# Four reorderings in a decoder layer: transpose halves on other banks, and moves on ScalarE and VectorE

## The chip, the cores and the metric

The kernel runs on one core of one Trainium2 chip. The core has five engines that run side by side and meet only at semaphores: TensorE (matmuls; the profile shows them as PE, and the loads of their stationary operand as PEld), VectorE (DVE), ScalarE (ACT), GpSimd (POOL) and SyncE (SP), whose queue issues most DMAs. Each engine takes its instructions strictly in the order in which they are written. The metric is the device time of one execution in microseconds, the median over runs; lower is better.

## The reference, cut to what matters

Three blocks follow each other, each with a residual and a layer norm, for 16 batches of 256 tokens by 512 channels, in fp32:

```
x = layernorm(x + attention(x, Wq, bq, Wk, bk, Wv, bv, Wo, bo))   # 16 heads of 32, causal
x = layernorm(x + wkv(time_decay, time_first, k=x, v=ctx))        # recurrence over the tokens
x = layernorm(x + gated_attention(x, W_gate, W_qkv))              # one head's k and v per token

wkv, one token:   q = max(pp, u + k);  y = (e^(pp-q) aa + e^(u+k-q) v) / (e^(pp-q) bb + e^(u+k-q))
gated:            idx = argmax(softmax(x @ W_gate.T));  k, v = k[idx], v[idx] * gate[idx]
                  y = softmax(causal(q @ k.T / sqrt(32))) @ v    # 16 query heads share k and v
```

## The kernel before

Every fp32 product is made of three matmuls of operands split into a high and a low part (`products`, L476 to L489: L486 is high by high, L487 and L488 the two mixed ones). ScalarE writes the high part from the PSUM bank (an ACTIVATE copy), VectorE then writes the low part as the difference of bank and high part, and that frees the bank.

The eight PSUM banks are fixed by name: `pp` and `pw` take projections and transposes of x, `sq0/1` the scores whose row maxima are wanted, `sk0/1` the transposed scores for the exponentials, `po` the attention outputs, `pt` small transposes. `pt` has two users that take turns: the transposed row maxima of a group of four heads (`max_a`, `max_f`, TensorE L548), and the transposed attention output of a group (`out_transpose`, TensorE L613).

Batches are pipelined three deep. Pass `t` of the loop (`iteration(t)`, t = 1 to 15, on every engine a list of calls written out by hand) holds the first attention of batch t, the second half of the wkv recurrence of batch r = t-1, and the gated attention of batch b = t-2; its end holds the projections of batch t+1 and the first half of the recurrence of batch t. The third part is there in passes 2 to 15, so 14 times. After the loop `ending()` finishes batches 14 and 15. Order on an engine is the order of these calls; waits are semaphore counts inside them.

The places that the change and the prediction touch, in the order of a pass:

- `x2_transpose(b)` (TensorE, L633 to L645) turns the normalised x of batch b, two channel halves of four 128x128 transposes (L621), one into `pp`, one into `pw`. The `pp` half waits for `pa_free` (ScalarE's copy of the value projection of batch t out of `pp`), the `pw` half for `w_free` (VectorE has read the recurrence's keys out of `pw`, `recurrence_start`, L1586). ScalarE's `x2_split_hi` (L1363) and VectorE's `x2_split_lo` (L1626) empty them.
- `project_f(b, PF_Q)` (TensorE) is the first query projection from these halves, into `pp`. It starts once half 0 is out of `pp`, and waits for half 1 only at its third channel chunk:

```python
if job == PF_Q:
    def each(c):
        if c == HC:
            pe.wait_ge(u_free, U_JOBS * b + U_X2 + 1)
```

- `max_a(t, g)` (TensorE) transposes the row maxima of group g into `pt`. It waits on two counts: the maxima (VectorE L1529) and `a_free`, that is, all earlier users of `pt` have been read. With `A_M = (0, 1, 3, 5)` and `A_OT = (2, 4, 6, 7)`, `max_a(t, 2)` needs three readers done, the last of them `out_lo(t, 0)`; `max_a(t, 3)` needs five, the last of them `out_lo(t, 1)`.
- `out_hi(t, g)` (ScalarE, L1188) and `out_lo(t, g)` (VectorE, L1650) read the transposed output of group g from `pt`; the second increments `a_free`.
- `divide(r, c)` (VectorE, L1605) is the reciprocal of the recurrence's denominator for channel chunk c; `quotient` on GpSimd and `y_transpose` on TensorE use it.
- `exps_a(t, g, i)` (ScalarE, L1163) are the exponentials of score tile i of group g.
- `pick_value(chf, b, c)` (VectorE, L1698, L1701, L1710) selects each token's value head out of the projection of token chunk c.
- `scores_sq` (TensorE): tile n of the scores (n = 3g + i) goes to bank `sq[n % 2]`, and waits until the maxima of tile n-2 have been taken (`pe.wait_ge(s_max, TILES * b + n - 1)`). So `sq_f(b, 1, 2)`, tile 5, waits for the maxima of tile 3, which `maxima_f(b, 1, 0, 1)` takes.

Of the kernel before, what the change touches and what calls it, by code (L numbers as in the profile page):

```python
# [47 lines left out]
def build(nc, x_d, xT_d, ctxT_d, weights_d, gate_d, ch_bias_d, row_bias_d, decay_d, first_d, out_d):  # L48
# [18 lines left out]
    with ctx:  # L67
# [176 lines left out]
        def x_of(b):  # L244
            return x_bufs[b % 3]
# [228 lines left out]
        def _(pe):  # L474
# [157 lines left out]

            def x2_transpose(b):  # L633
                pe.wait_ge(x2_ready, b + 1)
                pe.wait_ge(pa_free, values_done(min(b + 2, NB)))
                wait(pe, pf_free, PF_JOBS * b)
                turn_half(pp, x_of(b), 0).then_inc(pf_job, 1)

                if b < LAST - 1:
                    pe.wait_ge(w_free, W_JOBS * (b + 1) + W_X1J + 2)  # L640
                elif b == LAST - 1:
                    pe.wait_ge(w_free, W_JOBS * (b + 1) + W_X1J + 1)
                else:
                    pe.wait_ge(w_free, W_JOBS * (b + 1))
                turn_half(pw, x_of(b), 1).then_inc(u_job, 1)  # L645

            def y_transpose(b, half):

# [80 lines left out]

            def project_f(b, job, middle=None):  # L730

                each = None
                if job == PF_Q:

                    def each(c):
                        if c == HC:
                            pe.wait_ge(u_free, U_JOBS * b + U_X2 + 1)
                weight_split(b, W_FQ if job < PF_K else W_FK if job < PF_V else W_FV)
                bank = bank_f(b, job)
                if bank is pw and job == PF_K + 1:  # L740
                    pe.wait_ge(u_free, U_JOBS * (b + 1))
                    if b == LAST - 1:
                        pe.wait_ge(w_free, W_JOBS * (b + 1) + W_YJ + 1)
                else:
                    if bank is pw and job == PF_V + 1 and not is_last(b):
                        pe.wait_ge(w_free, W_JOBS * (b + 2))
                    two = job > PF_Q if is_last(b) else job == PF_V if b == LAST - 1 else job >= PF_V
                    pe.wait_ge(pf_free, PF_JOBS * b + (job - 1 if two else job))
                if job < PF_K:
                    mm = channels_out(bank, W_FQ, job - PF_Q, middle, each=each)  # L750
                elif job < PF_V:
                    mm = tokens_out(bank, W_FK, job - PF_K, middle=middle)
                else:
                    mm = tokens_out(bank, W_FV, job - PF_V, middle=middle)
                mm.then_inc(pf_job, 1)
# [392 lines left out]
        def _(act):  # L1148
# [130 lines left out]
            def iteration(t, last=False):  # L1279
                r, b = t - 1, t - 2  # L1280
                f = b >= 0

                if b >= 1:
                    row_hi_a(t, 0, f_mrow[NG - 1], 32 * b)
                else:
                    row_hi_a(t, 0, a_mrow[NG - 1], 32 * t)
                value_out(t, 1)
                if f:
                    x2_split_hi(b)
                exps_a(t, 0, 0, 1)  # L1290
                exps_a(t, 0, 2)
                row_hi_a(t, 1)
                carry_exps(r, 2)
                now_exps(r, 2)
                copy_a(t, 0)
                carry_exps(r, 3)
                now_exps(r, 3)
                if f:
                    fq_hi(b, 0)
                exps_a(t, 1, 0, 1)  # L1300
                exps_a(t, 1, 2)
                out_hi(t, 0)
                if b >= 1:
                    third_norm(b - 1, x_of(b - 1))
                copy_a(t, 1)
                row_hi_a(t, 2)
                if f:
                    fq_hi(b, 1)
                exps_a(t, 2, 0, 1)
                out_hi(t, 1)  # L1310
                exps_a(t, 2, 2)
                row_hi_a(t, 3)
                if f:
                    gate_sums(b)
                copy_a(t, 2)
                exps_a(t, 3, 0, 1)
                out_hi(t, 2)
                exps_a(t, 3, 2)
                copy_a(t, 3)
                out_hi(t, 3)  # L1320
                if f:
                    row_hi_f(b, 0, a_mrow[NG - 1], 32 * (t + 1))
                if not last:
                    x_split_hi(t + 1)
                if f:
                    exps_f(b, 0, 0, 1)
                    row_hi_f(b, 1)
                    exps_f(b, 0, 2)
                    copy_f(b, 0)
                if last:  # L1330
                    return
                if f:
                    exps_f(b, 1, 0, 1)
                    exps_f(b, 1, 2)
                qk_hi(t + 1, PA_Q)
                if f:
                    row_hi_f(b, 2)
                    copy_f(b, 1)
                carry_exps(t, 0)
                carry_exps(t, 1)  # L1340
                if f:
                    exps_f(b, 2, 0, 1)
                qk_hi(t + 1, PA_Q + 1)
                if f:
                    exps_f(b, 2, 2)
                    row_hi_f(b, 3)
                    copy_f(b, 2)
                now_exps(t, 0)
                now_exps(t, 1)
                qk_hi(t + 1, PA_K)  # L1350
                if f:
                    exps_f(b, 3, 0, 1)
                qk_hi(t + 1, PA_K + 1)
                if f:
                    exps_f(b, 3, 2)
                    copy_f(b, 3)
                value_out(t + 1, 0)

            def x2_split_hi(b):
                for half, s_job, count, bank in ((0, pf_job, PF_JOBS * b + PF_X2 + 1, pp),  # L1360
                                                 (1, u_job, U_JOBS * b + U_X2 + 1, pw)):
                    act.wait_ge(s_job, count)
                    A.activation(xt_hi[:, HC * half:HC * (half + 1), :].rearrange("p c t -> p (c t)"), bank[:],  # L1363
                                 ACT.Copy).then_inc(x2_hi, 1)
# [147 lines left out]
        def _(dve):  # L1512
# [109 lines left out]
            def x2_split_lo(b, half):  # L1622
                dve.wait_ge(x2_hi, 2 * b + half + 1)
                part = slice(HC * half, HC * (half + 1))
                bank, s_free = ((pp, pf_free), (pw, u_free))[half]
                V.tensor_tensor(xt_lo[:, part, :].rearrange("p c t -> p (c t)"), bank[:],  # L1626
                                xt_hi[:, part, :].rearrange("p c t -> p (c t)").bitcast(f32), ALU.subtract)\
                    .then_inc(s_free, 1)
# [101 lines left out]
            def iteration(t, last=False):  # L1730
# [26 lines left out]
                normalise_a(cha, t, 0)  # L1757
                maxima_a(t, 2, 2)
                sums(r, 3)
                out_lo(t, 0)  # L1760
                divide(r, 2)
                if f:
                    gate_out(b)
                rows_a(t, 2)
# [24 lines left out]
                if f:  # L1789
                    maxima_f(b, 0, 2)  # L1790
                    pick_value(chf, b, 0)
                    rows_f(b, 0)
                    maxima_f(b, 1, 0, 1)
                    pick_value(chf, b, 1)
                    assert chf.n == F_LINK_PICKED + 1
                first_residual(t, 0, x_t)
                if f:
                    maxima_f(b, 1, 2)
# [403 lines left out]
```

## Time and profile before

| | |
|---|---|
| Time, median of 3 runs | 1460.46 us (1459.87 to 1461.47) |
| The profiled execution | 1461.47 us, its span 1459.7 us |
| TensorE matmul busy, weight loads busy | 1388.7 us (95%), 1111.4 us (76%) |
| VectorE, ScalarE, GpSimd busy | 1086.5 us (74%), 649.4 us (44%), 380.3 us (26%) |
| Mean granted clock of TensorE | 0.987 of 2.4 GHz |
| DMA | 119.50 MB, mean 82 GB/s |
| Chain that ended last | PE 76%, SP's queue 5%, DVE 4%, ACT 2% |

Busy shares are averages over the whole span. The loop's 14 full passes lie between about 166 and 1320 us and are alike; the opening and the ending are looser. A row of the time line gives the start, the duration, the engine, the line of the kernel, what is written from what, and in brackets how long the engine had been idle before it, and what released it. Durations of neighbouring rows on an engine overlap by about 0.1 us, since an instruction starts while the one before it drains; the distance from one start to the next is what an instruction costs the engine.

### The profile page before, as it was taken

To read this page: it belongs to the slowest core of one execution; us is meant where nothing else is said; L and a number is where in the kernel's file an instruction comes from. 1 tells how busy PE (TensorE), PEld (TensorE's weight loads), DVE (VectorE), ACT (ScalarE), POOL (GpSimd) and SP (SyncE) were. 2 spreads that over 40 slices of the span, in tenths; PEclk is the share of its full clock that TensorE was granted. 3 is DMA by queue.
4 is the path that set the end of the run, shared out by engine and by line. 5 is a ranking of instruction groups with operands and counts; after the bars stand their busy time and mean duration, and the time that the engine had idled before them with its cause. 6 is when DMAs were issued, how large, how long until landed. Compare 5 with 4: busy or idle time off the path is not lost.

```text
span 1459.7 us, 26609 instructions
## 1 busy us (share of the span) xinstructions
PE 1388.7 (95%) x9908; PEld 1111.4 (76%) x9908; DVE 1086.5 (74%) x2258; ACT 649.4 (44%) x1459; POOL 380.3 (26%) x520
## 2 busy tenths in 40 slices
PE   7787999999999999999999999999999999999796
PEld 6575778878787787878788778877877877786563
DVE  5366777787787777788777788877878877779663
ACT  3543525455453544535353454535345453545123
POOL 1235322232232223213223221322322132223100
PEclk9999999999999999999999999999999999999897
DMA  5531423314143332414333240433324043331110
GB/s 173 176 91 41 95 81 84 99 42 116 43 96 95 85 99 52 114 34 110 81 85 101 63 112 24 109 81 85 99 58 115 27 106 84 85 84 46 30 44 30
DMA packets 63199, 119.50 MB, mean 82 GB/s; under 512 B 14304, under 2 KB 32736, under 8 KB 63072
## 3 DMA queue, kind: packets, MB, share of 16 engines
q1 hardware_dynamic: 60128, 112.03, 30.5%
q10 hardware_dynamic: 2944, 5.77, 1.2%
q8 instruction: 80, 1.31, 0.4%
q14 instruction: 47, 0.39, 0.1%
HBM read 32.81 MB, written 8.39 MB: 28 GB/s over the span
## 4 chain that ended last, share of the span: by engine, by line
PE 76%; SPq 5%; DVE 4%; ACT 2%; issue 1%; DMA 1%; POOL 0%; ACTq 0%; POOLq 0%; DVEq 0%
PE pp L486 8%; PE pp L488 8%; PE pp L487 8%; PE po L591 8%; PE pw L486 5%; PE pw L488 5%; PE pw L487 5%; SPq L318 4%; PE sk L511 4%; PE sq L511 3%; PE sq L532 3%; PE po L595 3%; PE po L605 3%; PE sq L526 3%; PE sk L564 3%; PE sk L574 2%
## 5 line engine op out<-in xcount | busy, mean ns | idle before, releaser
L1529 DVE TENSOR_REDUCE neg_max<-sq 128x2 f32<-128x512 f32 (+1 forms) x384 | 252.3, 684 | 115.1 <-PE sq L511 113.8
L1163 ACT ACTIVATE prob<-sk 128x512 f32<-128x512 f32 x384 | 215.8, 597 | 230.1 <-PE sk L511 225.3
L486 PE MATMUL pp<-xt_hi,w_hi 128*128 128x256 f32 x616 | 188.9, 307 | 11.7 <-DVE w_lo L1516 7.4
L488 PE MATMUL pp<-xt_hi,w_lo 128*128 128x256 f32 x616 | 175.6, 285 | 0.0
L487 PE MATMUL pp<-xt_lo,w_hi 128*128 128x256 f32 x616 | 175.5, 285 | 0.0
L1174 ACT ACTIVATE o_ch<-po 128x512 f32<-128x512 f32 x128 | 76.4, 597 | 159.1 <-PE po L595 157.6
L2050 POOL TENSOR_TENSOR w_ev<-w_e,w_val 128x256 f32<-128x256 f32 x64 | 46.1, 720 | 353.2 <-ACT w_e L1220 320.0
L486 PEld LDWEIGHTS pp<-xt_hi,w_hi 128*128 128x128 f32 x616 | 119.9, 195 | 13.9 <-issue 10.3
L511 PE MATMUL sk<-mask_kq,ident_b 128*128 128x256 bf16 (+1 forms) x384 | 124.1, 323 | 0.0
L511 PE MATMUL sq<-mask_qk,ident_b 128*128 128x256 bf16 (+1 forms) x384 | 123.7, 322 | 0.0
L487 PEld LDWEIGHTS pp<-xt_lo,w_hi 128*128 128x128 f32 x616 | 119.5, 194 | 0.3
L488 PEld LDWEIGHTS pp<-xt_hi,w_lo 128*128 128x128 f32 x616 | 118.9, 193 | 0.0
L1605 DVE RECIPROCAL w_key<-w_key 128x256 f32<-128x256 f32 x64 | 111.4, 1741 | 0.0
L1553 DVE RECIPROCAL o_rec<-po 128x8 f32<-128x8 f32 x128 | 25.9, 202 | 113.9 <-PE po L605 113.3
L1196 ACT ACTIVATE max_rows<-pt 8x128 fp32r<-8x128 f32 x128 | 33.4, 261 | 152.6 <-PE pt L548 150.9
L486 PE MATMUL pp<-w_hi,xt_hi 128*128 128x512 f32 x200 | 90.3, 452 | 1.0 <-DVE picked L1698 1.0
L486 PE MATMUL pw<-w_hi,xt_hi 128*128 128x512 f32 x180 | 82.4, 458 | 4.1 <-DVE x L1611 3.6
L2034 POOL TENSOR_TENSOR x<-x,bo_row 128x512 f32<-128x512 f32 x32 | 40.4, 1286 | 166.1 <-DMA x<-in_x 166.1
L591 PE MATMUL po<-prob,v_f 128*33 128x256 f32 x512 | 80.7, 393 | 2.7 <-ACT prob L1163 2.5
L564 PE MATMUL sk<-q_stack,kf_stack 98*128 98x512 f32 x192 | 80.4, 458 | 1.9 <-ACT prob L1163 1.1
L591 PE MATMUL po<-prob,v_a 128*33 128x256 f32 x512 | 79.2, 387 | 1.7 <-ACT prob L1163 1.5
L605 PE MATMUL po<-ident,o_ch 128*128 128x128 f32 x512 | 77.3, 273 | 2.1 <-ACT o_ch L1174 2.1
(203 smaller groups left out, 3667.4 us busy)
## 6 DMA issues: line engine op xcount, KB each, us to landing
q_stack<-q_hi SPq DMA_DIRECT2D x256, 128.0 KB, 2.4
q_stack<-q_lo SPq DMA_DIRECT2D x128, 128.0 KB, 2.4
k_stack<-k_hi SPq DMA_DIRECT2D x128, 128.0 KB, 2.3
x_raw<-in_xT SPq DMA_DIRECT2D x16, 512.0 KB, 3.8
k_stack<-k_lo SPq DMA_DIRECT2D x64, 128.0 KB, 2.3
x<-in_x SPq DMA_DIRECT2D x16, 512.0 KB, 4.5
w_val<-in_ctxT SPq DMA_DIRECT2D x64, 128.0 KB, 2.1
out_y<-x SPq DMA_DIRECT2D x13, 512.0 KB, 2.9
```

The costliest lines, as they stand in the source:

```text
L318: sp.dma_start(dst[lo:lo + HD, HG * g:HG * (g + 1), :].bitcast(f32), src[HD * g:HD * (g + 1), :, :].bitcast(f32)).then_inc(s, 16)
L486: T.matmul(out, lh, rh, start=(c == 0), stop=False, skip_group_check=True)
L487: T.matmul(out, lh, rl, start=False, stop=False, skip_group_check=True)
L488: mm = T.matmul(out, ll, rh, start=False, stop=(c == CC - 1), skip_group_check=True)
L511: return T.matmul(out, ident_b[:], tile[:].unsqueeze(1).to_broadcast([P, heads, P]), start=False, stop=True, skip_group_check=True)
L564: T.matmul(out[:].rearrange("p (h q) -> p h q", h=heads), key(h, lo, P, rows), q_stack[0:rows, h:h + heads, q], start=True, stop=False, sk ...
L591: T.matmul(po[VW * j:VW * j + HD + 1, at:at + S], value(0, HG * g + k), prob0[:, k, :], start=True, stop=False, skip_group_check=True)
L605: mm = T.transpose(po[:, at:at + P], o_ch[:, pair, P * c:P * (c + 1)], ident[:])
L1163: A.activation(dst, sk[n % 2][:], ACT.Exp, scale=SCALE).then_inc(s_exp, 1)
L1174: A.activation(o_ch[:].rearrange("p h q -> p (h q)"), po[:], ACT.Copy).then_inc(s_och, 1)
L1529: V.tensor_reduce(dst, src, AX.X, ALU.max, negate=True).then_inc(s_max, 1)
L1605: V.reciprocal(key, key).then_inc(w_rec, 1)
```

## The change

It has four parts, all orders of existing work; no instruction is added or removed on any engine, and SP's list stays as it is.

1. `x2_transpose`: the halves trade banks. Half 0 now goes to `pw` and is turned first, half 1 goes to `pp` second. ScalarE's and VectorE's split follow (half 0 from `pw`, half 1 from `pp`). `project_f(b, PF_Q)` waits for both halves before its first matmul: for `u_free` by a plain wait, and for `pf_free`, which now means that half 1 has left `pp`. The optional per-chunk callback of this projection is gone.
2. ScalarE: `exps_a(t, 2, 2)` stands before `out_hi(t, 1)`.
3. VectorE: `divide(r, 2)` stands before `out_lo(t, 0)`.
4. VectorE: `pick_value(chf, b, 1)` stands before `maxima_f(b, 1, 0, 1)`.

```diff
@@ x2_transpose (TensorE)
                 pe.wait_ge(x2_ready, b + 1)
-                pe.wait_ge(pa_free, values_done(min(b + 2, NB)))
-                wait(pe, pf_free, PF_JOBS * b)
-                turn_half(pp, x_of(b), 0).then_inc(pf_job, 1)
 
                 if b < LAST - 1:
                     pe.wait_ge(w_free, W_JOBS * (b + 1) + W_X1J + 2)
...
-                turn_half(pw, x_of(b), 1).then_inc(u_job, 1)
+                turn_half(pw, x_of(b), 0).then_inc(u_job, 1)
+
+                pe.wait_ge(pa_free, values_done(min(b + 2, NB)))
+                wait(pe, pf_free, PF_JOBS * b)
+                turn_half(pp, x_of(b), 1).then_inc(pf_job, 1)
@@ project_f (TensorE)
-                each = None
                 if job == PF_Q:
 
-                    def each(c):
-                        if c == HC:
-                            pe.wait_ge(u_free, U_JOBS * b + U_X2 + 1)
+                    pe.wait_ge(u_free, U_JOBS * b + U_X2 + 1)
...
-                    mm = channels_out(bank, W_FQ, job - PF_Q, middle, each=each)
+                    mm = channels_out(bank, W_FQ, job - PF_Q, middle)
@@ iteration (ScalarE)
                 exps_a(t, 2, 0, 1)
+                exps_a(t, 2, 2)
                 out_hi(t, 1)
-                exps_a(t, 2, 2)
@@ x2_split_hi (ScalarE)
-                for half, s_job, count, bank in ((0, pf_job, PF_JOBS * b + PF_X2 + 1, pp),
-                                                 (1, u_job, U_JOBS * b + U_X2 + 1, pw)):
+                for half, s_job, count, bank in ((0, u_job, U_JOBS * b + U_X2 + 1, pw),
+                                                 (1, pf_job, PF_JOBS * b + PF_X2 + 1, pp)):
@@ x2_split_lo (VectorE)
-                bank, s_free = ((pp, pf_free), (pw, u_free))[half]
+                bank, s_free = ((pw, u_free), (pp, pf_free))[half]
@@ iteration (VectorE)
                 sums(r, 3)
+                divide(r, 2)
                 out_lo(t, 0)
-                divide(r, 2)
...
                     rows_f(b, 0)
-                    maxima_f(b, 1, 0, 1)
                     pick_value(chf, b, 1)
                     assert chf.n == F_LINK_PICKED + 1
+                    maxima_f(b, 1, 0, 1)
```

On VectorE in pass 2, after the second scan of the recurrence (L1599 before, L1597 now, `w_max`), before the change:

```order
L1599 SCALAR_TENSOR_TENSOR w_max<-w_e,w_ev 128x256
L1650 SCALAR_TENSOR_TENSOR k_lo<-pt,ch_bias,k_hi 128x256
L1605 RECIPROCAL w_key<-w_key 128x256
L1672 COPY logit_t<-pw 16x256
L1534 TENSOR_TENSOR max_rows<-pt,max_rows 8x128
```

and with it:

```order
L1597 SCALAR_TENSOR_TENSOR w_max<-w_e,w_ev 128x256
L1603 RECIPROCAL w_key<-w_key 128x256
L1648 SCALAR_TENSOR_TENSOR k_lo<-pt,ch_bias,k_hi 128x256
L1670 COPY logit_t<-pw 16x256
L1532 TENSOR_TENSOR max_rows<-pt,max_rows 8x128
```

The reading of `pt` (`k_lo`, that is `out_lo(t, 0)`) has moved behind the reciprocal.

On VectorE in pass 2, at the picking of the values (`picked`, `v_sel`, `v_f`) and the maxima of the gated scores (`neg_max`), before the change:

```order
L1534 TENSOR_TENSOR max_rows<-pt,max_rows 8x128
L1529 TENSOR_REDUCE neg_max<-sq 128x4
L1529 TENSOR_REDUCE neg_max<-sq 128x2
L1698 TENSOR_TENSOR picked<-pw,g_ind 128x512
L1701 TENSOR_REDUCE v_sel<-picked 128x32
L1710 TENSOR_SCALAR v_f<-v_sel,g_val 128x32
L1664 TENSOR_TENSOR x<-pp,x 128x512
```

and with it:

```order
L1532 TENSOR_TENSOR max_rows<-pt,max_rows 8x128
L1696 TENSOR_TENSOR picked<-pw,g_ind 128x512
L1699 TENSOR_REDUCE v_sel<-picked 128x32
L1708 TENSOR_SCALAR v_f<-v_sel,g_val 128x32
L1527 TENSOR_REDUCE neg_max<-sq 128x4
L1527 TENSOR_REDUCE neg_max<-sq 128x2
L1662 TENSOR_TENSOR x<-pp,x 128x512
```

Three instructions of the pick now stand ahead of the two reductions.

On TensorE in pass 2, the first matmuls of the PF_Q projection behind the transposed maxima of group 1, with the semaphores on which they wait, before the change:

```order
L548 MATMUL pt<-ident,neg_max 8x128 [waits a_free,a_max]
L486 MATMUL pp<-xt_hi,w_hi 128x256 [waits pf_free,w_split_late]
L487 MATMUL pp<-xt_lo,w_hi 128x256
L488 MATMUL pp<-xt_hi,w_lo 128x256
L486 MATMUL pp<-xt_hi,w_hi 128x256
L487 MATMUL pp<-xt_lo,w_hi 128x256
L488 MATMUL pp<-xt_hi,w_lo 128x256
L486 MATMUL pp<-xt_hi,w_hi 128x256 [waits u_free]
```

and with it:

```order
L548 MATMUL pt<-ident,neg_max 8x128 [waits a_free,a_max]
L486 MATMUL pp<-xt_hi,w_hi 128x256 [waits pf_free,w_split_late,u_free]
L487 MATMUL pp<-xt_lo,w_hi 128x256
L488 MATMUL pp<-xt_hi,w_lo 128x256
L486 MATMUL pp<-xt_hi,w_hi 128x256
L487 MATMUL pp<-xt_lo,w_hi 128x256
L488 MATMUL pp<-xt_hi,w_lo 128x256
L486 MATMUL pp<-xt_hi,w_hi 128x256
```

The wait for the other half has moved six matmuls up, and `pf_free` now stands for half 1.

## Rows read from the trace of the kernel before

**Rows 1.** Busy time of stretches: us, PE, PEld, DVE, ACT, POOL, clock, DMA, GB/s

```profile
335.30:419.70 84.40, 84.20 (x614) 67.87 (x612) 66.53 (x140) 39.47 (x89) 22.49 (x31) 1.00 0.34 83
...
130.00:165.00 35.00, 28.31 (x176) 23.41 (x174) 22.92 (x48) 9.83 (x24) 16.87 (x19) 1.00 0.30 70
...
1345.00:1360.00 15.00, 11.40 (x54) 8.56 (x53) 11.63 (x22) 3.51 (x10) 6.98 (x8) 0.78 0.47 107
```

**Rows 2.** Time line of PEld: start, duration, line, operands, idle before and releaser

```profile
336.40 0.30 PEld L569 LDWEIGHTS sk<-q_stack,k_stack 98*128 98x128 f32 x2 [0.21 <-issue]
...
417.34 0.08 PEld L548 LDWEIGHTS pt<-ident,neg_max 128*8 128x8 f32 x1 [0.52 <-DVE neg_max L1529]
```

**Rows 3.** Time line, pass 4, from the x2 transposes to the PF_Q projection

```profile
334.77 0.48 DVE L1586 SCALAR_TENSOR_TENSOR w_d<-pw,decay,w_max 128x255 f32<-128x255 f32 x1
...
335.39 0.60 PE L621 MATMUL pp<-ident,x 128*128 128x128 f32 x4
...
338.40 0.68 DVE L1626 TENSOR_TENSOR xt_lo<-pw,xt_hi 128x512 fp32r<-128x512 f32 x1
...
338.57 0.36 PE L486 MATMUL pp<-xt_hi,w_hi 128*128 128x256 f32 x1
```

**Rows 4.** Time line of the ending, the same projection waiting for VectorE

```profile
1330.66 0.69 DVE L1626 TENSOR_TENSOR xt_lo<-pp,xt_hi 128x512 fp32r<-128x512 f32 x1
...
1331.40 0.38 PE L486 MATMUL pp<-xt_hi,w_hi 128*128 128x256 f32 x1 [0.17 <-DVE xt_lo L1626]
```

**Rows 5.** Time line, pass 4, around `out_lo(t, 0)` and `max_a(t, 2)`

```profile
345.76 0.74 POOL L2059 TENSOR_TENSOR w_key<-w_e,w_d 128x256 f32<-128x256 f32 x1 [1.21 <-DVE w_max L1599]
...
349.06 0.45 DVE L1650 SCALAR_TENSOR_TENSOR k_lo<-pt,ch_bias,k_hi 128x256 fp32r<-128x256 f32 x1
349.44 1.74 DVE L1605 RECIPROCAL w_key<-w_key 128x256 f32<-128x256 f32 x1
...
349.79 0.27 PE L548 MATMUL pt<-ident,neg_max 128*8 128x128 f32 x1
...
351.10 0.35 DVE L1672 COPY logit_t<-pw 16x256 f32<-16x256 f32 x1
```

**Rows 6.** Time line, pass 4, around `out_hi(t, 1)` and `max_a(t, 3)`

```profile
356.06 0.49 ACT L1188 ACTIVATE k_hi<-pt,ch_bias 128x256 fp32r<-128x256 f32 x1
...
356.25 0.39 PE L511 MATMUL sk<-mask_kq,ident_b 128*128 128x512 bf16 x1
...
356.68 0.60 ACT L1163 ACTIVATE prob<-sk 128x512 f32<-128x512 f32 x1
...
356.74 0.47 DVE L1650 SCALAR_TENSOR_TENSOR k_lo<-pt,ch_bias,k_hi 128x256 fp32r<-128x256 f32 x1
...
357.88 0.27 PE L548 MATMUL pt<-ident,neg_max 128*8 128x128 f32 x1
```

**Rows 7.** Time line, pass 4, around the pick and `sq_f(b, 1, 2)`; last, from the ending

```profile
377.73 1.27 DVE L1529 TENSOR_REDUCE neg_max<-sq 128x4 f32<-128x512 f32 x2
...
378.92 0.67 DVE L1698 TENSOR_TENSOR picked<-pw,g_ind 128x512 f32<-128x512 f32 x1
...
379.86 0.40 PE L532 MATMUL sq<-kf_stack,q_stack 96*128 96x256 f32 x2
...
381.03 0.69 DVE L1664 TENSOR_TENSOR x<-pp,x 128x512 f32<-128x512 f32 x1
...
384.43 0.15 PEld L591 LDWEIGHTS po<-prob,v_f 128*33 128x33 f32 x4 [0.36 <-issue]
...
1368.93 0.51 PE L532 MATMUL sq<-kf_stack,q_stack 96*128 96x256 f32 x2 [1.03 <-DVE neg_max L1529]
```

**Rows 8.** Time line of pass 1, around `out_lo(1, 0)`, `max_a(1, 2)`, `max_a(1, 3)`

```profile
114.01 0.45 DVE L1650 SCALAR_TENSOR_TENSOR k_lo<-pt,ch_bias,k_hi 128x256 fp32r<-128x256 f32 x1
...
114.61 0.27 PE L548 MATMUL pt<-ident,neg_max 128*8 128x128 f32 x1 [0.68 <-DVE k_lo L1650]
...
120.88 0.27 PE L548 MATMUL pt<-ident,neg_max 128*8 128x128 f32 x1
```

## The prediction, made before the run

> **What bounds the kernel now.** I first read the busy times of one pass of the loop, the first row of [rows 1]. In the 84.4 us from one pair of x2 transposes to the next, TensorE has matmuls in flight for 84.2 us at the full 2.4 GHz (clock 1.00), VectorE works 66.5, ScalarE 39.5, GpSimd 22.5. Then I read the time line of TensorE's weight loads for the waits inside such a pass. The largest is 0.52 us, ahead of the transposed maxima of the next batch's group 0; the one ahead of `sk_a(t, 0)` is 0.21 [rows 2]. Both are round trips that TensorE starts itself: it produces a score tile, VectorE takes its maxima, TensorE goes on. Such a wait moves along when TensorE is late; it does not shrink. So in the loop TensorE is the bound, nothing runs ahead of it that could give time back, and an order that frees nothing for TensorE can gain next to nothing. The question for each part is whether TensorE now meets a wait that it passed before, and by how much.
>
> A semaphore from VectorE reaches TensorE 0.05 us after the recorded end: `xt_lo` ends at 1330.66 + 0.69 = 1331.35, the projection that waits for it starts at 1331.40 [rows 4]. I use 0.05 throughout. All rows are of pass 4; the same instructions stand in each of the 14 passes with a third part (2 to 15).
>
> **Part 1, the halves trade banks.** For TensorE's transposes nothing changes: the first pair must now wait for the recurrence's keys, read by 334.77 + 0.48 = 335.25, so it can go from 335.30, and it went at 335.39 [rows 3]. No gain, no loss; what there was to win is bounded by the 0.21 of rows 2 behind them, and I take 0. The projection behind them is another matter. It started at 338.57, while VectorE worked on the second half from 338.40 to 339.08 [rows 3]; the six matmuls of chunks 0 and 1 covered that. Now the first matmul overwrites the bank that holds the second half, so it waits until 339.08 + 0.05 = 339.13: 0.56 us. VectorE cannot do this half earlier, since it has the maxima of tile (1, 2) ahead of it, and these come from TensorE. Bounds: 0 if VectorE were 0.5 us earlier, 0.68 for a whole `xt_lo` between; I take 0.56.
>
> **Part 3, the reciprocal ahead of `out_lo(t, 0)`.** This is the largest. `out_lo(t, 0)` ran from 349.06 to 349.51, 0.28 us before TensorE's `max_a(t, 2)` at 349.79, which needs `pt` [rows 5]. So that much was the whole slack. The reciprocal costs VectorE 351.10 - 349.44 = 1.66 us from start to next start, and its input from GpSimd is there at 345.76 + 0.74 = 346.50, so it starts at once. With it first, `out_lo` runs from 349.06 + 1.66 = 350.72 to 351.17, and `max_a(t, 2)` starts at 351.22 instead of 349.79: 1.43 us. Queued behind it on TensorE is the whole second query projection; ScalarE's high part of the maxima, VectorE's low part and SP's two small DMAs come later by less than TensorE itself, so they add no second wait. GpSimd gets its quotient 0.4 us sooner, and nobody stood waiting for it. Bounds: below, 0, if `pt` were not shared, which the counts in the code exclude; above, the full 1.66.
>
> **Part 2, `exps_a(t, 2, 2)` ahead of `out_hi(t, 1)`.** The exponentials wait for their scores until 356.25 + 0.39 = 356.64 and started at 356.68 anyway [rows 6], so they gain nothing. `out_hi`, which used the gap at 356.06, must now come after them: 0.5 us later than 356.68 (its 0.60 less the overlap of 0.1), at 357.18, to 357.67. VectorE's `out_lo(t, 1)`, before at 356.74 to 357.21, runs from 357.71 to 358.18, and `max_a(t, 3)` starts at 358.23 instead of 357.88: 0.35 us. VectorE's gating chain is pushed back by 1 us too; its users on TensorE come over 3 us later, so I count it at nothing, and at up to 0.5 us if that cover were gone.
>
> **Part 4, the pick ahead of the maxima.** The two reductions started at 377.73, one every 0.60 us, so tile 3 was done at 378.4, and `sq_f(b, 1, 2)` on TensorE took its bank at 379.86 [rows 7]: 1.4 us of slack. The pick costs 381.03 - 378.92 = 2.11 us [rows 7] (its three instructions wait for each other). The reductions now start at 377.73 + 2.11 = 379.84, tile 3 is done at 380.53, TensorE goes at 380.58: 0.72 us. A score matmul that starts after a wait also shows its weight load: 0.51 us against 0.40 for the same one without a wait [rows 7], 0.11 more. Together 0.83, less a few hundredths where the next wait on the maxima is met: 0.80. Bounds: 0.61 (2.11 less the slack of 1.4, less 0.1) and 0.83. The picked values are free earlier, but nobody waited for them.
>
> **Pass 1 and the ending.** In pass 1, which has no third part, parts 2 and 3 act alone. There `max_a(1, 2)` already waits for `out_lo` (0.68 at 114.61) [rows 8], and comes 1.6 us later; the DMA of its rows, for which TensorE waits next, takes back some of it: I take 1.2. `max_a(1, 3)` at 120.88 [rows 8] moves by about 1.0, as `out_hi` has to wait for the exponentials. In the ending part 1 acts twice: I count one 0.56 and let the other fall into a wait for the low part of the queries. Sum 2.8, bounds 0.5 and 3.5.
>
> **The sum.** 0.56 + 1.43 + 0.35 + 0.80 = 3.14 us a pass, times 14 = 44.0, plus 2.8 = 46.8. The four add up, since each lies at another place of the pass, and behind each VectorE stands idle waiting for TensorE before the next place, so no lateness of VectorE is carried over and none covers another. The profiled execution took 1461.47 us (span 1459.7 plus 1.8 around it), which gives 1508.3; the median of the runs lies 1.0 lower, so I forecast 1507.3 us, slower by 3.2%.
>
> **The rivals.**
>
> *The waits overlap with what is there (partial absorption).* Only waits that TensorE has now can be taken back. If the 0.52 and 0.21 of rows 2 and a half of the smallest new one (0.35) were taken back, a pass would cost 3.14 - 0.73 - 0.18 = 2.23 us more, and the kernel 1460.5 + 14 x 2.23 + 2 = 1494. For it: 0.21 depends partly on SP's queue. Against: 0.52 is a round trip. Chance 0.12.
>
> The Trainium skill (Perfetto Trace Analysis, section Identifying the Most-Contended Engine) says that matmul busy time tells little of TensorE's headroom, and that the busy share of weight loads is the better measure. Here that share is 67.87 of 84.40, or 80%, against 99.8% for the matmuls [rows 1]. By that rule a fifth of a pass, 17 us, would be headroom, and 3.1 us of waits could vanish in it: 1460.5, no change. I give this 0.02. The time line speaks against it: a wait can only vanish in a wait, and the largest of a pass is 0.52 us [rows 2].
>
> *The lateness spreads.* Each delay also moves requests in SP's queue and GpSimd's work, and a stall begets another one at `sk_a(t, 0)` or `sk_a(t, 3)`: one more 0.5 us in most passes, 1507 + 14 x 0.5 = 1514. For it: the DMA chain ahead of `sk_a(t, 0)` is tight (0.21 already). Against: the added waits lie elsewhere, and give DMAs more time. Chance 0.10.
>
> *The clock falls.* In the ending, where TensorE waits often, the granted clock averages 0.78 over 15 us [rows 1], a part of it at 1.2 GHz; that costs 0.22 x 15 = 3.3 us. One such fall in each pass would cost 46 us more: 1553. Against: between 130 and 165 us TensorE is busy only 28.31 of 35 us, 81%, and keeps 1.00 [rows 1]; the changed pass would be busy 84.2 of 87.5, 96%. Chance 0.02. The Trainium skill (TensorE: Matmul & The Clock Gate, Part 1) says that the gate goes by how busy the array has lately been; by that rule and the row of 81% the loop keeps its clock.
>
> *Faster.* The one wait that the change could shorten is the 0.36 us ahead of `values_f(b, 0)` at 384.43 [rows 7], which needs the picked values: the pick ends 1.2 us sooner. If that wait went, and the slacks of parts 1 to 3 were misread, it would be 14 x 0.36 = 5.0 less: 1455.4. It decides only if the pick is what ended last there, and it was done by 381.03, 3.4 us before. Chance 0.02.
>
> **How the numbers follow.** Forecast 0.72, absorption 0.12, spreading 0.10, clock 0.02, no change 0.02, faster 0.02. The forecast's own range is 1499 to 1515: with parts 1 and 2 at half (0.28 and 0.17 instead of 0.56 and 0.35) and 0.5 outside the loop it is 1460.5 + 14 x 2.68 + 0.5 = 1499, with the upper bounds of all terms (0.68, 1.66, 0.5, 0.83, and 3.5 outside) 1460.5 + 14 x 3.67 + 3.5 = 1515. To leave out no more than 2 in 10 I take 1493 to 1514. A difference of 0.2%, 2.9 us, is about what can be told from no change. Faster 0.02, the same 0.02, slower 0.96.
>
> **What would show it right or wrong.** In the time line after, TensorE should show in each of passes 2 to 15 four new waits, all released by VectorE: about 0.6 us ahead of the first matmul of PF_Q (released by `xt_lo`), 1.4 to 1.6 ahead of the maxima transpose of group 2 and 0.4 to 0.6 ahead of that of group 3 (both by `k_lo`), and 0.8 ahead of the score tile 5 of batch b (by `neg_max`). The distance between pairs of x2 transposes should be 87.6 us instead of 84.4, TensorE's busy time unchanged, its clock 1.00. A missing wait at `max_a(t, 2)` would refute part 3 and take 20 us off; a distance of 87.6 with a total that differs by more than 6 us would put the error into pass 1 or the ending; a clock below 1.00 in the loop would make the clock rival right.

## The result, and the profile after

The changed kernel takes 1509.69 us (median of four runs, 1508.84 to 1512.72); the kernel before took 1460.91 beside it. The ratio is 1.0338, with a 95% interval of 1.0321 to 1.0356: slower by 3.4%, where 1507.3 us had been forecast. The profiled execution took 1509.66 us, its span 1507.8.

The busy times of pass 4, from one `pp` half of the x2 transposes to the next (columns as in [rows 1]), and the page's group of the score matmuls of the gated attention (busy and mean, then the idle time ahead of them), after:

```profile
344.13:432.12 87.99, 84.91 (x615) 68.04 (x613) 68.13 (x140) 39.48 (x89) 22.39 (x31) 1.00 0.32 79
...
L532 PE MATMUL sq<-kf_stack,q_stack 96*128 96x256 f32 x256 | 68.6, 350 | 14.7 <-DVE neg_max L1527 14.7
```

Beside the first row of [rows 1] the pass is 3.6 us longer with the same work and the same clock; TensorE's matmuls are in flight for 0.7 us more, so nearly all of the rest is waiting. The second row has what the score matmuls of the gated attention wait, 14.7 us, where this group waited 3.5 us before, all of it in the ending. The new part is part 4's: 0.82 us in each of passes 2 to 14 and 0.56 in pass 15, as the time line shows.

The time line of pass 4 after shows four new waits on TensorE (the first answers to [rows 3]); the last two rows are the old wait of [rows 2], still 0.52 (the other old one, ahead of `sk_a(t, 0)`, is still there too, with 0.18 for 0.21):

```profile
346.78 0.68 DVE L1624 TENSOR_TENSOR xt_lo<-pp,xt_hi 128x512 fp32r<-128x512 f32 x1
347.57 0.19 PEld L486 LDWEIGHTS pp<-xt_hi,w_hi 128*128 128x128 f32 x1 [0.58 <-issue]
347.61 0.36 PE L486 MATMUL pp<-xt_hi,w_hi 128*128 128x256 f32 x1 [0.41 <-DVE xt_lo L1624]
...
358.07 1.72 DVE L1603 RECIPROCAL w_key<-w_key 128x256 f32<-128x256 f32 x1
359.71 0.38 DVE L1648 SCALAR_TENSOR_TENSOR k_lo<-pt,ch_bias,k_hi 128x256 fp32r<-128x256 f32 x1
360.21 0.08 PEld L548 LDWEIGHTS pt<-ident,neg_max 128*8 128x8 f32 x1 [1.60 <-issue]
...
368.12 0.48 DVE L1648 SCALAR_TENSOR_TENSOR k_lo<-pt,ch_bias,k_hi 128x256 fp32r<-128x256 f32 x1 [0.86 <-ACT k_hi L1186]
368.72 0.08 PEld L548 LDWEIGHTS pt<-ident,neg_max 128*8 128x8 f32 x1 [0.69 <-issue]
...
386.29 0.68 DVE L1696 TENSOR_TENSOR picked<-pp,g_ind 128x512 f32<-128x512 f32 x1
...
388.12 0.24 DVE L1708 TENSOR_SCALAR v_f<-v_sel,g_val 128x32 f32<-128x32 f32 x1
388.48 2.41 POOL L2037 TENSOR_TENSOR xt_lo<-x_raw,xt_hi 128x1024 fp32r<-128x1024 f32 x1 [10.80 <-ACT xt_hi L1231]
388.60 0.67 DVE L1696 TENSOR_TENSOR picked<-pw,g_ind 128x512 f32<-128x512 f32 x1
...
389.30 1.12 DVE L1699 TENSOR_REDUCE v_sel<-picked 128x32 f32<-128x512 f32 x1
...
390.46 0.48 DVE L1708 TENSOR_SCALAR v_f<-v_sel,g_val 128x32 f32<-128x32 f32 x1
390.97 1.29 DVE L1527 TENSOR_REDUCE neg_max<-sq 128x4 f32<-128x512 f32 x2
391.71 0.30 PEld L532 LDWEIGHTS sq<-kf_stack,q_stack 96*128 96x128 f32 x2 [1.24 <-DVE neg_max L1527]
391.71 0.51 PE L532 MATMUL sq<-kf_stack,q_stack 96*128 96x256 f32 x2 [0.82 <-DVE neg_max L1527]
...
428.51 0.69 DVE L1527 TENSOR_REDUCE neg_max<-sq 128x2 f32<-128x512 f32 x1 [0.57 <-PE sq L511]
429.26 0.08 PEld L548 LDWEIGHTS pt<-ident,neg_max 128*8 128x8 f32 x1 [0.52 <-DVE neg_max L1527]
```

Read from top to bottom: TensorE waits 0.58 us at PF_Q, until `xt_lo` has left `pp`. It waits 1.60 at `max_a(t, 2)`, since `out_lo` (the row `k_lo<-pt`) comes only behind the reciprocal; in [rows 5] it started at 349.06 and kept nobody waiting. It waits 0.69 at `max_a(t, 3)`, behind `k_hi` and `k_lo` that come after the exponentials [rows 6]. And 1.24 at `sq_f(b, 1, 2)`, since the maxima come behind the pick. These waits are idle time of the weight loads, which is not the same as what the matmuls lose: laying the matmuls of pass 4 of both traces side by side, TensorE falls back by 0.64, 1.43, 0.44 and 1.09 us at the four places, and gains 0.05 at the next wait for maxima (3.55 of the 3.6).

Where the 48.1 us between the two spans are, by the distances between the pairs of x2 transposes on TensorE's time line:

```
                                   before      after       difference
start of the first pair            165.8       167.0        +1.2
13 distances, pass 2 on            1104.6      1149.1       +44.5  (3.42 each)
   of these, undisturbed ones       84.46       88.08        +3.62
14th distance (no project_a)        58.9        62.3        +3.4
15th distance (ending)              45.25       43.7        -1.6
from there to the end               85.1        85.7        +0.6
```

The 15th is shorter since TensorE's clock did not fall there: 15 us at that place have 0.78 in [rows 1], and after:

```profile
1393.00:1408.00 15.00, 11.85 (x73) 8.94 (x71) 12.73 (x26) 5.04 (x14) 7.11 (x9) 1.00 0.47 107
```

Over all profiles of this document, this distance is 43.5 to 43.7 in the three whose clock keeps 1.00 in it (after, e6, e11), and 44.3 to 45.7 in the others, where the clock averages 0.92 to 0.96. The start of the first pair lies between 163.5 and 167.7. So the outside of the loop scatters by 2 to 4 us between single profiles, and I read small differences from the distances in the loop.

### The profile page after: what moved, and what is told of

It reads as the page before. It is cut to its first block, busy times and chain, and to the rows that moved or that the text cites. A ratio compares the mean times of both kernels' runs of the same rounds, so it can differ in the third digit from the quotient of the medians.

```text
span 1507.8 us, 26652 instructions
## 1 busy us (share of the span) xinstructions
PE 1397.5 (93%) x9908; PEld 1112.9 (74%) x9908; DVE 1095.7 (73%) x2258; ACT 650.5 (43%) x1459; POOL 378.6 (25%) x520
## 4 chain that ended last, share of the span: by engine, by line
PE 63%; DVE 19%; issue 3%; SPq 2%; ACT 2%; DMA 1%; POOL 0%; ACTq 0%; POOLq 0%; DVEq 0%
PE po L591 7%; PE pp L486 6%; PE pp L488 6%; PE pp L487 6%; DVE neg_max L1527 5%; PE pw L486 4%; PE pw L488 4%; PE pw L487 4%; PE sk L564 3%; PE sq L532 3%; PE sk L511 3%; PE po L595 3%; PE po L605 3%; PE sq L511 3%; PE sq L526 2%
## 5 line engine op out<-in xcount | busy, mean ns | idle before, releaser
L532 PE MATMUL sq<-kf_stack,q_stack 96*128 96x256 f32 x256 | 68.6, 350 | 14.7 <-DVE neg_max L1527 14.7
```

Of the source, the lines that this page charges most:

```text
L532: T.matmul(out[:, S * k:S * (k + 1)], q_stack[0:3 * HD, h, P:S], key(h, 0, S, 3 * HD), start=(k == 0), stop=False, skip_group_check=True)
```

## The experiments

Each row of this table is a kernel of its own, from the kernel before with one edit (the last two from the changed kernel). "Distance" is that between pairs of x2 transposes in an undisturbed pass; before 84.46, after 88.08.

```
kernel              median us   ratio to before, 95%         distance
e1_banks            1467.06     1.0047 [1.0031, 1.0063]      85.14
e2_upfront          1469.69     1.0053 [1.0035, 1.0071]      85.08
e3_exps             1468.41     1.0045 [1.0030, 1.0060]      84.90
e4_divide           1482.98     1.0149 [1.0116, 1.0183]      85.90
e5_pick             1476.24     1.0115 [1.0101, 1.0129]      85.52
e6_pick_between     1461.27     1.0010 [1.0000, 1.0021]      84.49
e7_pick_pool        1470.35     1.0075 [1.0060, 1.0090]      85.30
e8_firstmax         1460.49     1.0002 [0.9991, 1.0014]      84.48
e9_sp_order         1455.53     0.9963 [0.9950, 0.9977]      84.31
e12_ctx_later       1457.07     0.9967 [0.9956, 0.9979]      84.31
e10_wait_order      1507.26     one run                      87.84
e11_without_divide  1488.44     1.0190 [1.0175, 1.0206]      86.59
```

**Part 1 alone, and its plain wait alone.** The first kernel has the whole of part 1. The second leaves the banks as before and has only this:

```diff
-                    def each(c):
-                        if c == HC:
-                            pe.wait_ge(u_free, U_JOBS * b + U_X2 + 1)
+                    pe.wait_ge(u_free, U_JOBS * b + U_X2 + 1)
```

> The kernel before with part 1 alone (halves trade banks, query projection waits for both). Theory A (each part adds its own wait on TensorE, and the waits add up): 0.61 us a pass as read from the changed kernel's trace (0.57 idle ahead of PF_Q), times 14 = 8.5, plus about 1 in the ending: 1460.9 + 9.5 = 1470.4. Rival B (the parts act on each other; alone, a wait is taken back by the DMA waits of the late passes): under 5 us, 1465 or less.

> The kernel before with only the plain wait: PF_Q waits for half 1 before its first matmul, banks and order of the halves as before. Theory A: the cost of part 1 is this wait and the bank trade itself costs nothing, so the time is that of part 1 alone, within 1.5 us: about 1470. Rival C (the trade of banks costs, by the later release of pp): clearly less than part 1 alone, 1462 to 1466.

Measured +0.68 and +0.62 us in an undisturbed pass (a quiet one, from here on; the late ones, from pass 10 on, have waits for DMAs besides). The trade of banks frees nothing for TensorE; all but the difference of 0.06 is that six matmuls no longer stand between TensorE and the second half. Over the 13 distances the two kernels are only 6.9 and 7.0 us longer, where 13 quiet passes would make 8.8 and 8.1: the late passes, which had waits before, take back 1 to 2 us. For part 1 alone that is 2 of the 3 us by which its time stays below what was expected; the rest stays open. The medians of the two kernels, 2.6 us apart, have intervals that overlap. In the second kernel TensorE starts sooner behind VectorE: here VectorE's result came at 339.61 + 0.68 = 340.29 and TensorE started 0.05 later, where after it was 0.11 (346.78 + 0.68 = 347.46 to 347.57 above). That led to the experiment on the order of waits.

```profile
339.61 0.68 DVE L1624 TENSOR_TENSOR xt_lo<-pw,xt_hi 128x512 fp32r<-128x512 f32 x1
340.34 0.19 PEld L486 LDWEIGHTS pp<-xt_hi,w_hi 128*128 128x128 f32 x1 [0.51 <-DVE xt_lo L1624]
```

**Part 2 alone.**

```diff
                 exps_a(t, 2, 0, 1)
+                exps_a(t, 2, 2)
                 out_hi(t, 1)
-                exps_a(t, 2, 2)
```

> The kernel before with part 2 alone (exponentials of tile 2 ahead of out_hi of group 1). Theory A: the changed kernel's trace shows TensorE 0.44 us later after the maxima transpose of group 3, times 14 = 6.2, plus 1 in pass 1: 1468.1. Rival B: in company with part 3 it cost 0.44, alone VectorE has slack there and it costs under 0.2 a pass: 1463 or less.

Measured +0.44, with a wait of 0.69 at `max_a(t, 3)` and no other new one.

**Part 3 alone, and the change without it.**

```diff
+                divide(r, 2)
                 out_lo(t, 0)
-                divide(r, 2)
```

> The kernel before with part 3 alone (reciprocal ahead of out_lo of group 0). Theory A: 1.43 us a pass, times 14 = 20.0, plus 1.2 in pass 1: 1482. Rival B: 10 us or less, because the waits at the maxima transposes of groups 2 and 3 share their cause, and part 2 had made VectorE late: 1471 or less.

> The changed kernel with part 3 undone (reciprocal behind out_lo again), parts 1, 2 and 4 as changed. Theory A (waits add up and none covers another): the pass falls from 88.08 to 88.08 - 1.44 = 86.64 us and the time by 21, to 1489. Rival B (other parts take over part of the wait once this one is gone): 1493 or more.

Measured +1.44 alone, and 88.08 - 86.59 = 1.49 as a part of the whole. The largest part costs nearly the same in both surroundings, so nothing covers it, and it covers nothing of the others.

**Part 4: alone, at a better place, and with GpSimd kept away.**

```diff
@@ e5_pick
-                    maxima_f(b, 1, 0, 1)
                     pick_value(chf, b, 1)
+                    maxima_f(b, 1, 0, 1)
@@ e6_pick_between
-                    maxima_f(b, 1, 0, 1)
+                    maxima_f(b, 1, 0)
                     pick_value(chf, b, 1)
+                    maxima_f(b, 1, 1)
@@ e7_pick_pool: as e5_pick, and on GpSimd ahead of x_split_lo(t + 1)
+                if b >= 0:
+                    wait_links_f(pool, b, F_LINK_PICKED + 1)
```

> The kernel before with part 4 alone (pick of the second value half ahead of two maxima). Theory A: TensorE 1.04 us later a pass (1.09 at score tile 5, less 0.05 at the next maxima), times 14 = 14.6: 1475.5, with v_f of the second half taking 0.48 us instead of 0.24 in each pass. Rival B (parts interact): 8 us or less.

> The kernel before with the pick between the two maxima: tile 3, then the pick, then tile 4. Theory A: TensorE waits only for tile 3 there, and this is done at the old time, so the 0.8 to 1.0 us wait does not appear and the time is that of before within 1.5 us: 1461. Rival D (it is the place of the pick, as VectorE's work or its use of the memory port ahead of score tiles, not the order against tile 3): most of the 14.6 us of the pick ahead of both maxima stays, 1470 or more.

> Part 4 alone as in the other run, and GpSimd's low part of the next input (2.4 us, from 388.5 in the changed kernel's trace) waits until the pick is over. Theory A with a shared port: v_f of the second half takes 0.24 again instead of 0.48, the wait at score tile 5 shrinks by 0.24 a pass, the time is 3.4 us under part 4 alone. Rival E (the longer v_f has another cause, such as the semaphore wait behind it): no difference from part 4 alone, or slower, since GpSimd comes later to the next projection's operand.

Part 4 alone costs 1.05 us a pass. In e6 the pick stands one reduction later, behind the maxima of tile 3, and costs nothing: the distance is 84.49 with no new wait. So what cost was not the pick as such, but that the maxima of tile 3 stood behind it; tile 4 is asked for later.

In e7 GpSimd's `xt_lo`, 2.4 us long, starts only when the second pick is done. Of e7, pass 4:

```profile
382.21 0.24 DVE L1710 TENSOR_SCALAR v_f<-v_sel,g_val 128x32 f32<-128x32 f32 x1
382.49 1.29 DVE L1529 TENSOR_REDUCE neg_max<-sq 128x4 f32<-128x512 f32 x2
382.53 2.38 POOL L2039 TENSOR_TENSOR xt_lo<-x_raw,xt_hi 128x1024 fp32r<-128x1024 f32 x1 [13.29 <-DVE v_f L1710]
383.23 0.30 PEld L532 LDWEIGHTS sq<-kf_stack,q_stack 96*128 96x128 f32 x2 [1.00 <-DVE neg_max L1529]
```

`v_f` is back at 0.24 us, TensorE's wait at 1.00 instead of 1.25, and the distance is shorter by 0.22. The lost 0.24 was GpSimd's doing. (The median fell by 5.9 us where 3.4 had been expected. The 13 distances fell by 2.7 and the profiled executions by 2.6; no trace shows the rest.) In the trace after, the stretched `v_f` ends at 390.46 + 0.48 = 390.94, just 0.05 behind GpSimd's `xt_lo` (388.48 + 2.41 = 390.89). It is so in all 13 passes in which they meet (0.03 to 0.05). Two other instructions show the same: one of 32 elements that usually takes 0.19 us, and one of 256 elements, first free and then held, with more left to do behind GpSimd's end. Of after, pass 4:

```profile
375.16 2.52 POOL L2032 TENSOR_TENSOR x<-x,bo_row 128x512 f32<-128x512 f32 x2 [8.16 <-DMA x<-in_x]
375.20 1.29 DVE L1704 TENSOR_TENSOR k<-k_sel,k 128x32 fp32r<-128x32 f32 x1
...
409.87 0.43 DVE L1715 TENSOR_TENSOR x<-x,o_tok 128x256 f32<-128x256 f32 x1
...
417.78 0.74 POOL L2060 TENSOR_TENSOR w_ev<-w_max,w_ev 128x256 f32<-128x256 f32 x1
417.88 0.92 DVE L1715 TENSOR_TENSOR x<-x,o_tok 128x256 f32<-128x256 f32 x1
```

The first ends at 376.49, 0.05 us after the first of GpSimd's two instructions of that row (376.44), and took nearly seven times as long as alone. The last ends at 418.80, 0.28 us after GpSimd's 418.52. Sharing at a lower speed does not fit: the end follows GpSimd's end by 0.04 to 0.05 us for 32 elements, whether the overlap is 0.43 or 1.24 us. So VectorE was held, and not slowed. The trace of before has the 0.92 too, in 13 passes. The Trainium skill (SBUF — State Buffer, section SBUF: two separate sides) says this of a VectorE instruction in a 2-port perf mode or with two SBUF inputs, and a GpSimd instruction that reads SBUF: whichever starts first holds the shared ports for its whole instruction. The traces agree for `x<-x,o_tok` and `k<-k_sel,k`, which have two SBUF inputs, and for `v_f`, which reads one tile and one number per partition; no run shows by which of the two conditions `v_f` is held. Not held up are `picked` (388.60, 0.67 as without GpSimd), which has one input in PSUM, and the reduction `v_sel` (389.30, 1.12 us where others take 1.03 to 1.10), which reads one SBUF tile and lies wholly inside GpSimd's instruction.

**The order of two waits.** In `max_transpose` TensorE waits for the maxima first and for `pt` second. This kernel is the changed one with the two exchanged:

```diff
-                pe.wait_ge(s_max, count)
                 wait(pe, s_before, before)
+                pe.wait_ge(s_max, count)
```

> The changed kernel with the two semaphore waits ahead of each maxima transpose in the other order (a_free first, the maxima second). In the changed kernel TensorE starts 0.12 us after out_lo's end where that wait comes last in the list, and 0.05 after a reduction's end. Theory H (the lag belongs to the place of a wait in the list: a late semaphore that is waited for by an instruction of its own is seen sooner than the one that the weight load carries, or the reverse): the lags trade places, 0.05 behind out_lo and 0.12 behind neg_max. Rival I (it belongs to the instruction that releases): 0.12 and 0.05 as before.

```profile
359.48 0.38 DVE L1648 SCALAR_TENSOR_TENSOR k_lo<-pt,ch_bias,k_hi 128x256 fp32r<-128x256 f32 x1
359.91 0.08 PEld L548 LDWEIGHTS pt<-ident,neg_max 128*8 128x8 f32 x1 [1.54 <-DVE k_lo L1648]
...
367.80 0.48 DVE L1648 SCALAR_TENSOR_TENSOR k_lo<-pt,ch_bias,k_hi 128x256 fp32r<-128x256 f32 x1 [0.85 <-ACT k_hi L1186]
368.34 0.08 PEld L548 LDWEIGHTS pt<-ident,neg_max 128*8 128x8 f32 x1 [0.61 <-DVE k_lo L1648]
...
428.13 0.69 DVE L1527 TENSOR_REDUCE neg_max<-sq 128x2 f32<-128x512 f32 x1 [0.57 <-PE sq L511]
428.93 0.08 PEld L548 LDWEIGHTS pt<-ident,neg_max 128*8 128x8 f32 x1 [0.58 <-issue]
```

The lags have traded places. From the end of `k_lo` to TensorE's start it is now 0.05 and 0.06 us (359.86 to 359.91, 368.28 to 368.34), after it was 0.12 (360.09 to 360.21, 368.60 to 368.72). From the end of `neg_max` it is now 0.11 (428.82 to 428.93), after it was 0.06 (429.20 to 429.26). So a wait written second in this list costs about 0.06 us more when it is the late one. Two lags gained and one lost make 0.07 us; the distance fell by 0.24, and where the rest comes from stays open.

**Does the 0.52 us wait of [rows 2] hold time that can be had?** Here the last score tile of group 0 stands one channel chunk of the projection earlier in TensorE's list, so that its maxima are ready when they are asked for:

```diff
-                project_a(t, PA_V + 1, {1: lambda: sq_a(t, 0, 2), 2: first_max})
+                project_a(t, PA_V + 1, {0: lambda: sq_a(t, 0, 2), 2: first_max})
```

> The kernel before with one other move: in the value projection at the start of a pass, score tile 2 of group 0 is issued ahead of chunk 0 instead of chunk 1; the maxima transpose stays ahead of chunk 2. The wait of 0.52 us ahead of that transpose is a round trip of this score tile; with 0.7 us more cover it should go, while the tile itself now waits about 0.15 us for the maxima of tile 0. Theory A: 0.3 us a pass faster, 14 times, 4 us: 1456.5, if the rows' DMA follows. Rival F (the DMA of the maxima rows sets sk_a(t, 0), and SP's queue is busy until after it): the gain turns up as a longer wait ahead of sk_a(t, 0) and the time stays at 1460.5.

The wait at `max_a` went, and the distance stayed at 84.48: the expected 4 us (Theory A) did not come. In its place the score tile itself waits 0.28 us, and its first matmul shows its weight load. Of e8, pass 4:

```profile
416.60 0.30 PEld L532 LDWEIGHTS sq<-k_stack,q_stack 96*128 96x128 f32 x2 [0.28 <-issue]
```

The gain did not turn up ahead of `sk_a(t, 0)` either, as Rival F had it. So this round trip moves along and does not shrink, as the prediction had it.

**SP's order.** The other wait of [rows 2], 0.21 ahead of `sk_a(t, 0)`, ended with a DMA. In the kernel before, SP issues the row of the maxima of group 0 behind the stacked queries of group 3. This moves it ahead:

```diff
-                q_stacks(t + 1, None, None, None, range(NG - 2, NG), f_sk if b >= 0 else a_sk,
-                         TILES * (b if b >= 0 else t), a_stk)
+                used = f_sk if b >= 0 else a_sk, TILES * (b if b >= 0 else t)
+                q_stacks(t + 1, None, None, None, range(NG - 2, NG - 1), *used, a_stk)
                 max_a(t + 1, 0)
+                q_stacks(t + 1, None, None, None, range(NG - 1, NG), *used, a_stk)
```

> The kernel before with one move in SP's list: the two DMAs of the first maxima rows of the next batch go ahead of the query stack of group 3 instead of behind it. Theory F (SP's queue sets sk_a(t, 0): its second row DMA is issued at 418.93, 0.35 us after the rows are ready, since SP is busy until 418.23): the wait of 0.2 us ahead of sk_a(t, 0) goes in the quiet passes, and 0.3 us of it in the longer ones, 14 x 0.2 to 0.3 = 3 to 4 us faster, 1457. Rival G (the time of the DMA itself sets it, or SP's idling for the rows makes the later stacks late): 1460.5 or slower.

SP's queue and the reader, before and with the move (its lines are one further):

```profile
417.64 0.59 SPq L318 DMA_DIRECT2D q_stack<-q_lo  x1
418.28 1.38 SPq L328 DMA_DIRECT2D q_stack<-max_rows  x2
```

```profile
414.27 0.27 ACT L1197 ACTIVATE max_rows<-pt 8x128 fp32r<-8x128 f32 x1 [3.38 <-PE pt L549]
414.56 1.38 SPq L328 DMA_DIRECT2D q_stack<-max_rows  x2
...
417.21 0.30 PEld L570 LDWEIGHTS sk<-q_stack,k_stack 98*128 98x128 f32 x2
```

SP now issues the row 0.02 us after ScalarE has written it (before, it was still issuing `q_lo` until 418.23), and `sk_a(t, 0)` goes without a wait. This kernel beats both: 1455.53 us, 0.37% below before, interval 0.23 to 0.50%. The thirteen distances are shorter by 3.4 us together: 0.15 in each quiet pass, and of longer waits at the same place (0.52 to 0.93 us, in six of the thirteen) two are left (0.61 and 0.69). In pass 4 TensorE is 0.25 us ahead at `sk_a(t, 0)` and loses 0.17 of it soon after, at a tile of the transposed scores that now waits 0.33 us for ScalarE's exponentials. What the median gained beyond the 3.4 us lies outside the loop; its one profile has an opening 2.4 us shorter than before, but the next kernel, with the same move, has one 0.9 us longer, so that is scatter.

In the late passes TensorE still waited 0.4 to 0.95 us ahead of `sq_a(t+1, 0)` for `k_lo` of group 0. The last kernel adds this to the one above:

```diff
+                k_stacks(t + 1, range(1, 2))
                 load_ctx(t, 2)
                 load_ctx(t, 3)
-                k_stacks(t + 1, range(1, 2))
```

> The kernel before with two moves in SP's list: the one of the run on SP's order (the row of the maxima of group 0 ahead of the queries of group 3) and the two loads of ctx that stand between k_stacks of groups 0 and 1 of batch t+1 put behind both. In the late passes TensorE waits 0.4 to 0.95 us ahead of sq_a(t+1, 0) for k_lo of group 0, which was issued in time (998.97 us) and landed only by 1002.9, while a load of ctx took 2.33 us to issue beside it. Theory A, the loads of ctx hold the landing up: these waits (five or six, 4 us in all) go, the thirteen distances come to 1097 to 1098 us instead of 1101.2, the time to about 1452. Theory B, the landing is late for another reason (or the loads of ctx are now late for GpSimd and a wait comes up behind them): no change from 1455.5, or a little more.

Theory B held: the five waits stayed (0.84, 0.63, 0.42, 1.02, 0.69), the thirteen distances sum to 1100.5 against 1101.2. Of this kernel's SP queue in such a pass:

```profile
1002.06 0.60 SPq L318 DMA_DIRECT2D k_stack<-k_lo  x1
1002.70 2.18 SPq L318 DMA_DIRECT2D k_stack<-k_hi  x2
```

What stands behind `k_lo` takes 2.18 us to issue instead of 1.15, whichever transfer it is. Something holds up issue and landing there in the late passes; what it is stays open. The run confirms the gain of the first move (ratio 0.9967).

## Why the prediction came out as it did

The mechanism was right in the main: four new waits at the four named places, released by the named VectorE instructions, and paid in full in the quiet passes. What it lacked is that GpSimd holds up an instruction of the moved pick. The terms of parts 1, 2 and 4 were too small, and the part outside the loop too large: the loop cost 3.9 us more than forecast and the rest 2.6 less. That the total came within 2.4 us is therefore partly luck.

- **Part 1**: 0.56 predicted, 0.62 to 0.68 measured. The wait was 0.58 where "about 0.6" stood. The step that missed is "I use 0.05 throughout" for the semaphore: here it was 0.11, with `pf_free` as the last of three waits, and 0.05 in the kernel where the late wait came first.
- **Part 3**: 1.43 predicted, 1.44 alone and 1.43 in the whole by the matmuls laid side by side (1.49 by the distances). The agreement to 0.01 is luck, as two small errors met: the lag was 0.12 and not 0.05, but `out_lo` took 0.38 behind the reciprocal and not 0.45.
- **Part 2**: 0.35 predicted, 0.44 measured. Again the lag, 0.12 for 0.05. [Rows 8] had shown it: 114.01 + 0.45 = 114.46 to a matmul at 114.61, 0.15 where [rows 4] have 0.05. I took one of two rows and called it the rule.
- **Part 4**: 0.80 predicted, 1.05 measured, outside the bounds of 0.61 to 0.83. The failed step is "the pick costs 381.03 - 378.92 = 2.11 us". It was 390.97 - 388.60 = 2.37 at its new place, since the move brings `v_f` under GpSimd's `xt_lo`. The trace of before held the warning: GpSimd's row there runs from 377.61 to 380.01, and the moved `v_f` would have started at 377.73 + 380.75 - 378.92 = 379.56, inside it (rows of before, below). The lock adds 0.25, and 0.80 + 0.25 is what was measured; without it the part costs 85.30 - 84.46 = 0.84. The 0.11 for the shown weight load held (0.51 us in both).

```profile
377.61 2.40 POOL L2039 TENSOR_TENSOR xt_lo<-x_raw,xt_hi 128x1024 fp32r<-128x1024 f32 x1 [10.60 <-ACT xt_hi L1233]
...
380.75 0.24 DVE L1710 TENSOR_SCALAR v_f<-v_sel,g_val 128x32 f32<-128x32 f32 x1
```

- **Adding up**: 0.68 + 0.44 + 1.44 + 1.05 = 3.61 from the single parts, 3.62 measured together. The claim that none covers another held in the quiet passes, to a few hundredths. In the late ones the waits were not paid in full: of 3.62 x 13 = 47.1 us the distances show 44.5, as the late passes of before hold waits for DMAs (`sk_a(t, 0)`, `sq_a(t+1, 0)`) of which the new waits took back 2.6 us. That is the rival of partial absorption, which is real, but took 0.2 us a pass where it had assumed 0.9.
- **Pass 1 and the ending**: 2.8 predicted. Pass 1 after shows both waits (below, against 0.68 and none in [rows 8]; there it is matmul time), and the first pair came 1.2 us later. Behind the loop the net was -1.0, as the clock did not fall this time. So 0.2 in place of 2.8, within what this part scatters. The loop gave 47.9 in place of 44.0.

```profile
114.44 0.27 PE L548 MATMUL pt<-ident,neg_max 128*8 128x128 f32 x1 [2.31 <-DVE k_lo L1648]
...
122.12 0.27 PE L548 MATMUL pt<-ident,neg_max 128*8 128x128 f32 x1 [1.00 <-DVE k_lo L1648]
```

- **The other rivals**: apart from the four, the quiet passes show no other new wait (lateness that spreads), and the 0.36 us ahead of `values_f(b, 0)` is still 0.36 (faster).
- **The clock** stayed at 1.00 in the loop, as argued, and the rival by which the new waits vanish in the idle time of the weight loads (76% busy before, 74% after) is refuted: in the quiet passes they were paid for in full.

## What to carry to other kernels

When an instruction is moved on VectorE, look at what GpSimd does at its new time, not only at its old one: `v_f` and `x<-x,o_tok`, which work between SBUF operands, lasted until GpSimd's instruction was finished, while the reduction `v_sel` and `picked` did not. On a bound engine, find the nearest waiter of each bank or tile and put work behind the operation it waits for: the same pick cost 1.05 us before the maxima of tile 3 and nothing after them. The list of a DMA queue is worth the same look; two small DMAs moved ahead of three others gave the only gain here.

## What the runs showed of the hardware that was not expected

- A semaphore reached TensorE 0.05 us after VectorE's end when its wait was written first, and 0.11 to 0.12 when it was written last of two or three (shown by exchanging the two of `max_transpose`; for the three of PF_Q by the kernel in which the late one comes first).
- VectorE's `v_f` of 128x32 between SBUF operands took 0.48 instead of 0.24 us, `k<-k_sel,k` of 128x32 1.29 instead of 0.19, `x<-x,o_tok` of 128x256 0.92 instead of 0.43, each until 0.03 to 0.05 or 0.28 us after the end of GpSimd's.
- Idle time on the weight-load row overstated the loss in three of four places: 0.58, 1.60, 0.69 and 1.24 us there were 0.64, 1.43, 0.44 and 1.09 of matmul time.
